# A decoder layer on one core: three stages' places in the order of the first and of the last batch

### What is the reference?

```
x = x + mamba(layernorm(x))     # twice normalised; 512 inner columns in 8 heads, state of 128, causal conv over 4 rows
x = x + xattn(layernorm(x), ctx)  # 16 heads of 16, adj added to the scores, masked keys, softmax over 512
x = x + ffn(layernorm(x))       # row s uses expert idx[s] of 8, idx from a position table alone
```

### Which lines change?

Two tables and one split change; no stage gets other instructions. The diff, cut to the entries that move anything (`FIRST` is rewritten as a whole for its early stages; below are some of its entries, and the resulting order of each engine is listed behind it):

```diff
 def conv_split(b):
-    return ((4, 1), (5, 0, 2, 3)) if b == 0 else ((4, 0, 2, 3), (5, 1))
+    return ((4, 3), (5, 0, 1, 2)) if b == 0 else ((4, 0, 2, 3), (5, 1))
 FIRST = {
...
-    ("k", 1): {"pe": -1380, "act": -1395}, ("ksplit",): {"sp": -1025, "dve": -1374},
+    ("k", 1): {"pe": -1899, "act": -1893}, ("ksplit",): {"sp": -1025, "dve": -1875},
...
-    ("q1", 0): {"pe": -455, "act": -688}, ("q2", 0): {"pe": -150, "act": -308}, ("qsplit", 0): {"dve": -120, "sp": -868},
+    ("q1", 0): {"pe": -455, "act": -688}, ("q2", 0): {"pe": -439, "act": -677}, ("qsplit", 0): {"dve": -239, "sp": -868},
...
-STAGES.update({("fw",): {"sp": 880}, ("fb",): {"pool": 600}})
-STAGES.update({("fg", k): {"pool": tick} for k, tick in enumerate((700, 820, 740, 780))})
+STAGES.update({("fw",): {"sp": 690}, ("fb",): {"pool": 600}})
+STAGES.update({("fg", k): {"pool": tick} for k, tick in enumerate((800, 830, 810, 820))})
...
 FINAL = {
+    ("xq", 2): {"dve": 290, "pool": 940}, ("q1", 2): {"pe": 300, "act": 300}, ("q2", 2): {"pe": 330, "act": 330}, ("qsplit", 2): {"dve": 360, "sp": 365},
+    ("qin", 2): {"sp": 370}, ("xq", 3): {"dve": 430, "pool": 1120}, ("q1", 3): {"pe": 440, "act": 440}, ("q2", 3): {"pe": 480, "act": 480},
+    ("qsplit", 3): {"dve": 520, "sp": 525}, ("qin", 3): {"sp": 530},
     ("ot", 2): {"pe": 1080, "act": 1100}, ("op", 2): {"pe": 1140, "dve": 1150, "sp": 1160},
```

More of the change, by code:

```diff
@@ L131 @@
 FIRST = {
[L132 to L139, removed]
@@ L140 @@
[L140 to L142 removed]
[1 row of a table removed]
+    ("ln1",): {"dve": -1919, "pool": -1919}, ("ln2",): {"dve": -1917}, ("ln2r",): {"dve": -1915, "pool": -1917, "sp": -1505},
@@ new lines @@
+    ("lnT",): {"pe": -1919, "act": -1919}, ("dt1",): {"pe": -1915, "act": -1913, "dve": -1911}, ("dtT",): {"pe": -1911, "act": -1915},
+    ("bc", 4): {"pe": -1917, "act": -1917}, ("conv", 4): {"pool": -1915}, ("bc", 5): {"pe": -1913, "act": -1911}, ("conv", 5): {"dve": -1909},
+    ("bc", 0): {"pe": -1909, "act": -1909}, ("conv", 0): {"dve": -1905}, ("bc", 1): {"pe": -1905, "act": -1905}, ("conv", 1): {"dve": -1901},
+    ("bc", 2): {"pe": -1901, "act": -1899}, ("conv", 2): {"dve": -1893}, ("bc", 3): {"pe": -1903, "act": -1903}, ("conv", 3): {"pool": -1913},
[4 rows of a table added]
@@ L145 @@
     ("op", 2): {"pe": 1235, "dve": 1260, "sp": 1510}, ("ot", 3): {"pe": 1480, "act": 1475}, ("op", 3): {"pe": 1520, "dve": 1550, "sp": 1580},
-    ("dmask", 0): {"pool": -1425}, ("seg", 0, 0): {"pe": -1225, "act": -1366}, ("seg", 1, 0): {"pe": -1198, "act": -1189},
-    ("gx", 0): {"pe": -1075, "act": -1108, "dve": -1071, "pool": -1279}, ("z", 0): {"pe": -1155, "act": -1163, "dve": -1085}, ("w", 0): {"dve": -1025},
-    ("inter", 0): {"pe": -1810, "dve": -828}, ("sdec", 0): {"pool": -1010}, ("intra", 0): {"pe": -995, "dve": -876},
+    ("dmask", 0): {"pool": -1911}, ("seg", 0, 0): {"pe": -1893, "act": -1883}, ("seg", 1, 0): {"pe": -1891, "act": -1881},
@@ L149 @@
+    ("gx", 0): {"pe": -1889, "act": -1879, "dve": -1877, "pool": -1909}, ("z", 0): {"pe": -1887, "act": -1877, "dve": -1873},
+    ("w", 0): {"dve": -1025}, ("inter", 0): {"pe": -1810, "dve": -828}, ("sdec", 0): {"pool": -1010}, ("intra", 0): {"pe": -995, "dve": -876},
     ("state", 0): {"pe": -1045, "dve": -1000}, ("gate", 0): {"act": -1003, "dve": -760}, ("gate2", 0): {"dve": -735, "pool": -570},
     ("o", 0): {"pe": -700, "act": -966}, ("x1", 0): {"pe": -630, "dve": -505, "pool": -541}, ("xq", 0): {"dve": -305, "pool": -70},
-    ("q1", 0): {"pe": -455, "act": -688}, ("q2", 0): {"pe": -150, "act": -308}, ("qsplit", 0): {"dve": -120, "sp": -868}, ("qin", 0): {"sp": -605},
@@ L152 @@
[L152 to L155, removed]
@@ new lines @@
+    ("qin", 0): {"sp": -605}, ("dmask", 1): {"pool": -1240}, ("seg", 0, 1): {"pe": -790, "act": -1006},
+    ("seg", 1, 1): {"pe": -818, "act": -1019}, ("gx", 1): {"pe": -950, "act": -1103, "dve": -871, "pool": -984},
+    ("z", 1): {"pe": -640, "act": -928, "dve": -535}, ("w", 1): {"dve": -510}, ("inter", 1): {"pe": -695, "dve": -648},
+    ("sdec", 1): {"pool": -615}, ("intra", 1): {"pe": -620, "dve": -476}, ("state", 1): {"pe": -545, "dve": -370},
+    ("gate", 1): {"act": -678, "dve": -440}, ("gate2", 1): {"dve": -230, "pool": -245}, ("o", 1): {"pe": -440, "act": -726},
@@ L159 @@
+    ("x1", 1): {"pe": -295, "dve": -155, "pool": -151}, ("xq", 1): {"dve": -115, "pool": 410}, ("q1", 1): {"pe": -40, "act": -213},
+    ("q2", 1): {"pe": 80, "act": 82}, ("qsplit", 1): {"dve": 200, "sp": -53}, ("qin", 1): {"sp": 245}, ("dmask", 2): {"pool": -330},
+    ("seg", 0, 2): {"pe": -475, "act": -746}, ("seg", 1, 2): {"pe": -473, "act": -734},
     ("gx", 2): {"pe": -530, "act": -863, "dve": -366, "pool": -314}, ("z", 2): {"pe": -560, "act": -893, "dve": -415}, ("w", 2): {"dve": -240},
@@ L165 @@
     ("gx", 3): {"pe": -320, "act": -538, "dve": -161, "pool": -194}, ("z", 3): {"pe": -95, "act": -248, "dve": -50}, ("w", 3): {"dve": -95},
[L166 to L171, removed]
-}
-STAGES.update({("fw",): {"sp": 880}, ("fb",): {"pool": 600}})
-STAGES.update({("fg", k): {"pool": tick} for k, tick in enumerate((700, 820, 740, 780))})
+    ("inter", 3): {"pe": -125, "dve": -88}, ("sdec", 3): {"pool": 420}, ("intra", 3): {"pe": -85, "dve": -36},
+    ("state", 3): {"pe": 450, "dve": 650}, ("gate", 3): {"act": 152, "dve": -15}, ("gate2", 3): {"dve": 190, "pool": 250},
+    ("o", 3): {"pe": -70, "act": -36}, ("x1", 3): {"pe": 200, "dve": 270, "pool": 404}, ("xq", 3): {"dve": 280, "pool": 740},
+    ("q1", 3): {"pe": 405, "act": 382}, ("q2", 3): {"pe": 540, "act": 517}, ("qsplit", 3): {"dve": 835, "sp": 667}, ("qin", 3): {"sp": 915},
+    ("cwb",): {"dve": -1913}, ("prep",): {"dve": -1887}, ("rload",): {"sp": 775}, ("r0",): {"act": -2570},
+    ("r1",): {"pe": -2260, "dve": -1430}, ("r2",): {"pe": 1685, "dve": -45}, ("r3",): {"pe": 200, "dve": -1425},
+}
+STAGES.update({("fw",): {"sp": 690}, ("fb",): {"pool": 600}})
+STAGES.update({("fg", k): {"pool": tick} for k, tick in enumerate((800, 830, 810, 820))})
 STAGES.update({("fs", k, n): {"dve": 980 + 80 * k + 20 * n} for k in range(STATS_IN) for n in range(B // 2)})
```

6 lines of the change are left out of this document (3 added, 3 removed), and 6 rows, old and new, of the table FIRST.

### What did one profiled run look like?

The page is one execution under the profiler, slowest core; times in us unless marked ns, Lnnn a source line. Parts: engine busy times, 40 slices in busy tenths (PEclk is TensorE's granted clock), DMA queues, the critical chain, the costliest instruction groups (busy, mean ns, idle before and its releaser), DMA issues. The chain is left out here.

```text
span 1253.7 us, 29926 instructions
## 1 busy us (share of the span) xinstructions
PE 1131.0 (90%) x10292; PEld 838.8 (67%) x10292; DVE 1011.4 (81%) x2536; ACT 781.0 (62%) x1452; POOL 641.8 (51%) x561
## 2 busy tenths in 40 slices
PE   4587999999999999999999999999999999957787
PEld 1255677777777677767777777767876777745544
DVE  6766888888879887888878887988787887747786
ACT  2224785767776677667666776667566766656632
POOL 4473467337832684456633783258344774120286
PEclk9798999999999999999999999999899999989999
DMA  7042105400422024401540053202340042143013
GB/s 209 0 118 77 52 3 147 123 27 27 124 89 85 27 69 106 119 5 40 139 121 24 27 133 87 77 26 71 89 129 17 26 118 77 36 149 102 15 33 135
DMA packets 101812, 96.52 MB, mean 77 GB/s; under 512 B 17341, under 2 KB 76992, under 8 KB 100896
## 3 DMA queue, kind: packets, MB, share of 16 engines
q1 hardware_dynamic: 92912, 76.42, 20.2%
q0 software_dynamic: 6528, 17.57, 6.1%
q10 hardware_dynamic: 2224, 0.62, 0.2%
HBM read 71.49 MB, written 27.26 MB: 79 GB/s over the span
## 5 line engine op out<-in xcount | busy, mean ns | idle before, releaser
L1000 ACT ACTIVATE T<-T,nmx 128x512 f32<-128x512 f32 x512 | 369.3, 724 | 219.9 <-DVE nmx L1406 217.0
L1406 DVE CUSTOM_DVE_ANT_0 T<-ps,am 128x512 f32<-128x512 f32 x512 | 347.9, 685 | 105.1 <-PE ps L552 102.0
L748 PE MATMUL pt<-ident,T 128*128 128x128 f32 x2048 | 313.6, 276 | 17.5 <-ACT PT L962 16.6
L748 PEld LDWEIGHTS pt<-ident,T 128*128 128x128 f32 x2048 | 250.0, 142 | 95.3 <-issue 41.2
L552 PE MATMUL ps<-k_st,q_st 128*128 128x512 f32 x512 | 260.6, 510 | 27.1 <-DMA q_st<-q_d 26.7
L962 ACT COPY PT<-pt 128x512 f32<-128x512 f32 x352 | 201.9, 574 | 16.4 <-PE pt L748 16.3
L1495 POOL TENSOR_TENSOR dmask<-triu,dA 128x1024 fp32r<-128x1024 f32 x64 | 133.1, 2145 | 49.5 <-DVE dA L1202 49.3
L767 PE MATMUL po<-PT,va 128*17 128x128 f32 x4096 | 137.6, 275 | 14.6 <-issue 7.4
L552 PEld LDWEIGHTS ps<-k_st,q_st 128*128 128x128 f32 x512 | 98.6, 193 | 57.3 <-DMA q_st<-q_d 30.2
L767 PEld LDWEIGHTS po<-PT,va 128*17 128x17 f32 x4096 | 102.4, 97 | 38.0 <-issue 37.8
L1533 POOL TENSOR_TENSOR rr<-se,nhalf 128x1 f32<-128x1 f32 x32 | 22.2, 695 | 204.1 <-DVE se L1288 181.3
(11 more groups left out here) (231 smaller groups left out, 1978.0 us busy)
## 6 DMA issues: line engine op xcount, KB each, us to landing
k_st<-k_d SPq DMA_DIRECT2D x256, 64.0 KB, 2.2
q_st<-q_d SPq DMA_DIRECT2D x256, 64.0 KB, 2.4
am<-in_mask SPq DMA_DIRECT2D x8, 1024.0 KB, 5.4
k_d<-kp SPq DMA_DIRECT2D x32, 256.0 KB, 2.6
am<-in_adj POOLq DMA_DIRECT2D x8, 1024.0 KB, 10.7
q_d<-qp SPq DMA_DIRECT2D x128, 64.0 KB, 1.6
xio<-in_x SPq DMA_DIRECT2D x8, 512.0 KB, 4.6
xio<-in_ctxT SPq DMA_DIRECT2D x8, 512.0 KB, 4.3
```

The costliest lines, as they stand in the source:

```text
L748: ins = pe.transpose(pt[u % 2][:, kt * P:(kt + 1) * P], T[:, u % RING, kt * P:(kt + 1) * P], ident[:, :])
L1000: act.activation(T[:, u % RING, :], T[:, u % RING, :], ACT.Exp, bias=nmx[:, u % RING:u % RING + 1], scale=-1.0).then_inc(sems["probs"], 1)
L1406: dve.tensor_tensor_reduce(T[:, u % RING, :], ps[(a * UNITS + u) % S_BANKS][:, :], ams[a % 2][:, qt, :], -1.0, 3e38, ALU.add, ALU.min, nmx ...
```

### How long did it take before?

| | |
|---|---|
| median of 3 runs | 1252.32 us (1251.17 to 1255.44) |
| the profiled execution | 1255.53 us |
| its span, first to last instruction | 1253.7 us |
| PE busy | 1131.0 us, 90% |
| DVE busy | 1011.4 us, 81% |
| ACT busy | 781.0 us, 62% |
| POOL busy | 641.8 us, 51% |
| granted TensorE clock, mean | 0.976 |
| first score product | 112.89 us |
| end of the last unit's products | 1179.3 us |

### What was expected?

PE, busy 90% of the span, was taken as the bound, so gains come from its waits. Batch 7's 15.7 us plus the prelude's 7.1 make 22.8, giving 1229.5 off the median; range 1222 to 1236, with the first two rivals to 1242.

### Did it help?

Run time went down by 1.1%.

The kernel after the change takes 1238.24 us (median of 4 runs, 1236.25 to 1241.96) against 1252.97 for the kernel before: ratio 0.9885, 95% interval 0.9853 to 0.9916. The profiled execution took 1241.96 us, its span is 1240.1 us. The same kernel, run again later, took 1234.97 (6 runs, 1231.08 to 1238.88), ratio 0.9833 (0.9804 to 0.9863). The two intervals overlap. So the change gives 14.7 us in the first comparison and some 21 in the second; 22.8 was forecast.

What follows compares the result with a forecast made beforehand.

Steps and rivals of the forecast that it cites:

- the end: Batch 7 as a whole: the moved query stages and weights load gain 15.7 us, between 12 and 17.
- Tile 2, 11.2 us: Batch 7, unit 32: an earlier split puts the write ahead of the gathers, closing a 10.21 us wait; gain 11.2 us.
- Tile 3, 2.8 us: Batch 7, unit 48: its write now meets the gathers, but reads land about 15 us early; gain 2.8 us.
- The gathers' ticks, nothing: Batch 7, POOL: the new ticks change no order and gathers stay ahead of tile 3's write; priced at nothing.
- The weights, 2.2 us: Batch 7, from slot 50: expert weights load earlier, so PE's 2.17 us wait goes; between nothing and 2.6.
- The moves, -0.5: Batch 7: query stages moved forward delay other PE work; charged 0.5 us, between 0 and 2.
- Prelude, chunk 0's product at 54.2: Prelude to the last silu: 8.0 us taken out, 3.8 coming in; start at 54.2, between 50.4 and 58.4.
- `w 0` at 62.0, done at 64, `intra 0` at 64.7: Prelude after chunk 0's first product: split and masks precede `w 0`, then `intra 0`; shift 2.7 us, between -1.0 and 6.4.
- the rule of the Trainium skill: Prelude: two-input DVE splits block against POOL's SBUF reads; `w 0` about 3 us later, prelude giving 4 us, not 7.
- units keep their distance: Behind the prelude's shift: later units keep their spacing; `qsplit 0` delays `inter 2` by 1.1 us, which comes back.
- Tile 0's 4.38 us: End of the prelude: `q2 0` moves earlier, reads land before PE finishes, and the 4.38 us wait goes whole.
- only the end gains: Rival, chance 0.20: DVE and POOL block each other and `ksplit` costs the prelude's gain; about 1235 to 1238 us.

Runs made afterwards that it cites:

- masks later and statistics spread: Changed kernel with batch 0's first two mask conversions behind state 0 on DVE and batch 7's gathered-row statistics over twice as many slots: 1230.43 us, ratio 0.9809.
- the prelude alone: Kernel before with only the new first-batch table and convolution split, batch 7 as before: 1250.12 us, ratio 0.997.
- PE kept busy: Changed kernel plus 25 unused 128x128 products in PE's idle holes of the first batch's prelude: 1235.81 us, ratio 0.9858.

### Why was the prediction right, and where not?

The direction, the size of the end and the range were right (1238.2, and 1235.0 in the repeat, in 1222 to 1242); 1229.5 was too low, and 22.8 us were forecast where 14.7 were measured. That the second comparison comes near 22.8 is in part luck: 4.7 of its 21.4 us lie in the middle, where the sum had nothing. By its own steps:

- **Tile 2, 11.2 us: right.** 11.4 measured; the write went out where forecast, once the middle's and the prelude's smaller gain is allowed for (1089.65, 2.4 us ahead of 1092), and the reads 1.0 us later than forecast. The cause, the write among the gathers, is shown by holding these back.
- **Tile 3, 2.8 us: right.** 3.1; the reads follow its write by 10.4 us in the first execution and 11.7 in the repeat, beside the gathers, and nothing waits.
- **The gathers' ticks, nothing: right.** POOL's order and rhythm are the same; no run changed them alone.
- **The weights, 2.2 us: the most mis-sized term of the end, 0.5.** The step took PE's wait of 2.17 us for the gain. In the stretch of 15.66 us DVE was busy for 14.50; after it is 14.43 of 15.17. PE's idle time lay in a stretch that DVE bounded, and the wait mostly moved: PE now waits 0.88 us for ACT and 1.47 us behind it there. The price could have been read from the windows view of before, and the version with masks later and statistics spread confirms it: over slots 47 to 59 DVE is busy 2.46 us less, and they take 2.05 us less.
- **The moves, -0.5: wrong in size, -1.1** at equal clock.
- **Prelude, chunk 0's product at 54.2: right**, 54.43. Of the 4.0 us that came in against the 8.0 taken out, for 3.8 forecast, 1.4 are later first taps (25.71 for 24.33) and 1.3 longer convolutions on DVE (18.0 us for 16.6).
- **`w 0` at 62.0, done at 64, `intra 0` at 64.7: the step that failed.** `w 0` came at 63.10 and ended at 66.0, `intra 0` came at 66.67. Three errors make the 2.0 us. The split was charged 4.6 us and took 2.0, so that with the `z` stage 1.0 us longer than forecast the masks started 1.3 us early. I charged 0.7 us for the masks, from rows with POOL idle; beside POOL they took 3.1. And `w 0` was charged 2.0 us and took 2.91, since it started inside POOL's second decay product. In the prelude alone the same errors cancel (masks 1.60 us, and 1.7 us early), so its 64.72 is the forecast's number by luck. Moving the masks took `intra 0` to 62.60. I weighed the rule of the Trainium skill (SBUF — State Buffer, Who interferes with whom) for the wrong instruction: the split ended half a microsecond into POOL's first product of `gx 0`, which started at 57.25 and took 1.42 us for 1.04, and wasn't slowed itself. The instruction with two SBUF inputs that was held is `w 0`. For the masks, the same section says that `tensor_scalar` can enter, if its operands allow, a mode that takes the ports shared with GpSimd, and that whichever instruction then comes first holds them to its end while the other is fully blocked. That is what the durations show: 1.85 and 2.11 us beside POOL's 1.90 and 2.08.
- **Behind it "units keep their distance", first score 41.1 us after `intra 0`: wrong.** 44.3 in the repeat: 2.25 at the low clock (1.6 to 2.7 in the six traces of this prelude) and 1.0 net from `q2 0` and `qsplit 0`, of which I had charged 1.1 and taken all back. The kernel before had such a low stretch too, 0.50 from 60 to 66 us, behind waits of 3.05 and 3.09 us; it lengthened the V projection ahead of `intra 0` to 2.95 us, for 1.89 after. From 62.74 PE worked on, and `intra 0` ran at clock 1.00. Now PE idles 3.5 to 3.9 us right ahead of it, and the low stretch lies behind that: in the repeat `intra 0` runs at about half the speed (3.68 us for 1.90), the lower of its two levels, and over 66 to 76 us the mean granted clock is 0.66. The prediction had no term for the clock there.
- **Tile 0's 4.38 us: gone as forecast**, but it was not free time to be had whole: the two lines above spent 3.1 of it. A part not forecast came back: from the first score to slot 7 are 8.04 us for 9.27, at a clock of 1.00 for 0.73, with PE no longer standing still just ahead.

So by slot 7 the prelude had given 1.5 us in the first execution (2.8 in the repeat, 6.3 in the prelude alone) where 7.1 was forecast, and the end 13.9 (11.2 in the first execution) where 15.7 was. The rival "only the end gains" named this outcome, 1235 to 1238, for nearly the right reason: DVE and POOL block each other, but at the masks and at `w 0`, not at `ksplit`.

What stays open is why two executions of one kernel differ by some microseconds in the middle, and whether the low clock of the first execution at 89 to 98 us (0.50) and in batch 7 has a cause in the change. Five other traces of the changed prelude don't show the first; two with further edits (PE kept busy, and masks later with statistics spread) show a shorter fall from 94 to 98 us. Open too is what a weights' placement that waits would cost, and what sets the cost of the moved query stages.

### What carries over to other kernels?

Before an idle time of one engine is booked as gain, read how busy the others are in the same stretch: where one is at 93%, as here, most of the wait moves to it. A short instruction on DVE ahead of a critical one is priced by what POOL runs at that moment, not by its quiet duration; order it behind the critical one. Small writes on which a read waits go well ahead of large gathers, or the gathers behind them.
